# VectorE's corrections, gate products and normalisations: behind the sums or directly behind a scan

**Trace summary.** How to read it: one execution, slowest core, us unless ns; L and a number is a source line. 1 busy time by engine, 2 the same in 40 slices (tenths; PEclk the granted TensorE clock), 3 DMA queues, 4 the chain that set the end, 5 groups by cost and what they waited for, 6 DMA issues and landing times. The chain is left out here.

```text
span 2238.9 us, 26218 instructions
## 1 busy us (share of the span) xinstructions
PE 1670.5 (75%) x6976; PEld 1029.6 (46%) x6976; DVE 2114.1 (94%) x2239; ACT 1238.5 (55%) x1908; POOL 1437.1 (64%) x701
## 2 busy tenths in 40 slices
PE   7668667787777877778777777777877787777557
PEld 2344454353544445444454545435454444545444
DVE  4999999999999999999999998999999999999983
ACT  3656745547555574645756465463756547564321
POOL 0676865767667676666857677576775757667640
PEclk9979868989878998799888898898998889888558
DMA  3101110111111111011110111111111011101100
GB/s 113 48 27 36 34 55 30 29 43 34 53 33 34 38 44 45 27 35 43 42 40 29 42 35 40 43 29 43 37 50 34 25 44 37 43 30 35 41 19 10
DMA packets 55600, 86.72 MB, mean 39 GB/s; under 512 B 7954, under 2 KB 21522, under 8 KB 55444
## 3 DMA queue, kind: packets, MB, share of 16 engines
q1 hardware_dynamic: 55444, 84.92, 12.8%
HBM read 80.18 MB, written 4.72 MB: 38 GB/s over the span
## 5 line engine op out<-in xcount | busy, mean ns | idle before, releaser
L484 POOL TENSOR_TENSOR drive<-dtx,b_wide 128x1024 f32<-128x1024 f32 x512 | 1216.0, 2375 | 684.9 <-DVE h L748 619.8
L748 DVE TENSOR_TENSOR_SCAN h<-decay,drive 128x1024 f32<-128x1024 f32 x512 | 1165.7, 2277 | 15.3 <-issue 9.9
L518 ACT ACTIVATE decay<-dt,a_neg 128x511 f32<-128x511 f32 x1024 | 662.8, 680 | 709.6 <-DVE h L748 702.5
L612 PE MATMUL h_t<-ident,h 128*128 128x128 f32 x4096 | 696.2, 310 | 417.3 <-DVE acc L772 389.0
L612 PEld LDWEIGHTS h_t<-ident,h 128*128 128x128 f32 x4096 | 522.8, 158 | 787.6 <-DVE acc L772 484.0
L772 DVE SCALAR_TENSOR_TENSOR acc<-h_t,c_nat,acc 128x512 f32<-128x512 f32 x1020 | 705.0, 730 | 11.9 <-PE h_t L612 11.5
L650 PE MATMUL banks<-x_in,conv_diag 128*128 128x512 f32 x512 | 257.8, 625 | 12.5 <-ACT xc L555 9.9
L650 PEld LDWEIGHTS banks<-x_in,conv_diag 128*128 128x128 f32 x512 | 93.8, 202 | 97.5 <-issue 77.9
L650 PE MATMUL banks<-normed_t,w_gate 128*128 128x512 f32 x192 | 110.4, 695 | 21.6 <-ACT sp_e L580 20.8
L650 PE MATMUL banks<-w_down,hidden 128*128 128x256 f32 x384 | 112.3, 448 | 16.8 <-DVE hidden L871 12.9
L650 PE MATMUL banks<-normed_t,w_up 128*128 128x512 f32 x192 | 106.6, 679 | 15.2 <-ACT hidden L598 15.2
(11 more groups left out here) (82 smaller groups left out, 1236.3 us busy)
## 6 DMA issues: line engine op xcount, KB each, us to landing
b_wide<-b_rows SPq DMA_DIRECT2D x256, 256.0 KB, 3.1
x<-in_u SPq DMA_DIRECT2D x16, 512.0 KB, 4.8
out<-x SPq DMA_DIRECT2D x16, 256.0 KB, 2.3
w_in<-in_in_proj_w SPq DMA_DIRECT2D x1, 1024.0 KB, 5.9
acc<-in_w_gate SPq DMA_DIRECT2D x1, 768.0 KB, 5.8
acc<-in_w_up SPq DMA_DIRECT2D x1, 768.0 KB, 8.0
hidden<-in_w_down SPq DMA_DIRECT2D x1, 768.0 KB, 9.6
w_out<-in_out_proj_w SPq DMA_DIRECT2D x1, 512.0 KB
```

Of the source, the lines that this page charges most:

```text
L484: pool.tensor_tensor(drive[:, at:at + 2, :], dtx[:, r, j:j + 2, :], b_wide[:, step % RING, :].unsqueeze(1).broadcast_to([P, 2, L]), ALU.mu ...
L518: act.activation(decay[:, slot % RING, lo:lo + L - 1], dt[:, r, j, lo:lo + L - 1], ACT.Exp, scale=a_neg[:, r, j, n:n + 1]).then_inc(decay_ ...
L612: last = pe.transpose(h_t[:, number % 2, j * P:(j + 1) * P], h[:, step % 2, j, t * P:(t + 1) * P], ident[:, :])
L748: dve.tensor_tensor_scan(pair(h[:, step % 2], j), pair(decay, bank), pair(drive, bank), 0.0, ALU.mult, ALU.add).then_inc(scan_made, 2)
```

**Timings so far.**

| what | value |
| --- | --- |
| time, median of 3 | 2239.13 us (2238.47 to 2245.37) |
| profiled execution | 2241.17 us, span 2238.9 us |
| VectorE (DVE) busy | 2114.1 us, 94% |
| TensorE (PE) busy | 1670.5 us, 75% |
| GpSimd (POOL) busy | 1437.1 us, 64% |
| ScalarE (ACT) busy | 1238.5 us, 55% |
| scans, L748 | 512 of 2277 ns, 1165.7 us |
| sums, L772 | 1020 of 730 ns (overlapping), 705.0 us |
| drives, L484 | 512 of 2375 ns, 1216.0 us |

**Task.**

```python
def _ssm_scan(x, dt, A, Bm, Cm, D, z):            # per direction, 512 channels, 16 states
    def step(h, inp):
        x_t, dt_t, B_t, C_t = inp
        dA = jnp.exp(dt_t[:, :, None] * A[None])
        h = dA * h + (dt_t * x_t)[:, :, None] * B_t[:, None, :]
        y = jnp.einsum('bdn,bn->bd', h, C_t) + D * x_t
        return (h, y)
    ...
    return ys.swapaxes(0, 1) * jax.nn.silu(z)

def _branch(x_in, z, ...):
    xc = silu(causal_conv(x_in)); proj = xc @ xp_w.T
    dt, Bm, Cm = jnp.split(proj, [64, 80], axis=-1)
    dt = jax.nn.softplus(dt @ dt_w.T + dt_b)
    return _ssm_scan(xc, dt, -jnp.exp(A_log), Bm, Cm, Dp, z)

x = x + _layernorm((y_fwd + y_bwd) @ out_proj_w.T)      # of _layernorm(x)
x = x + _layernorm((silu(n @ wg.T) * (n @ wu.T)) @ wd.T)  # n = _layernorm(x)
```

**Change tried.** VectorE's pieces of five names (the softplus corrections of both directions, the gate products, the normalisations of x and x1; not their statistics) get the even slot that follows in place of the odd one. In an even slot the pieces now come between the scan and the slot's sum; in an odd slot they stay behind the sum. So the order of a pair becomes scan, moved pieces, sum, sum, other pieces. The lists of the other engines are unchanged.

```diff
+BEHIND_SCAN = ('dt_fwd', 'dt_bwd', 'gate', 'norm_in', 'norm_x1')
...
-                mine.append((min((slot + by_name.get(name, lag)) // 2 * 2 + 1, SLOTS - 1), name, arg, whose, part))
+                behind_scan = engine == "dve" and not part and name in BEHIND_SCAN
+                mine.append((min((slot + by_name.get(name, lag)) // 2 * 2 + 1 + behind_scan, SLOTS - 1), name, arg, whose, part))
...
-def walk(eng, engine, unit, piece, drain):
+def walk(eng, engine, unit, piece, drain, after=lambda row, slot: None):
...
         for slot in range(SLOTS):
             unit(row, slot)
+            if slot % 2:
+                after(row, slot)
             for _, name, arg, whose, part in (x for x in lists[engine] if x[0] == slot):
                 if whose != NEXT or following:
                     piece(row + whose, name, arg, part)
+            if slot % 2 == 0:
+                after(row, slot)
...
             def unit(row, slot):
                 if slot % 2 == 0:
                     scan(row, slot)
+
+            def after(row, slot):
                 step, t = divmod(slot - J, J)
                 if step >= 0:
                     accumulate(row, step, t)
...
-            walk(dve, "dve", unit, piece, drain)
+            walk(dve, "dve", unit, piece, drain, after)
```

**Estimate beforehand.** The prediction took VectorE, busy for 94% of the span, to bound the kernel. It summed 2239 - 65 + 16 = 2190 us for the likeliest case, about 2230 if the drive gets in, with a range of 2170 to 2233 us.

**After the run.** Change in run time: +0.72%.

| kernel | time, median | ratio to before, 95% interval |
| --- | --- | --- |
| before | 2239.13 us (5 runs, 2235.94 to 2245.37) | |
| after | 2256.97 us (5 runs, 2253.29 to 2257.69) | 1.0072 [1.0054, 1.0090] |

A forecast was written before the change was run, and what follows sets the result against it.

The forecast's parts named there:

- VectorE bounds the kernel: Whole kernel: VectorE is busy for 94% of the span, so what moved pieces gain or lose is kernel time.
- The correction finds GpSimd idle directly behind the next scan: Softplus corrections on VectorE: GpSimd's drive there is already made and the next dt product waits for the correction; 0.68 us each.
- The forecast gain of 48.6 us: Softplus corrections no longer waiting for the drive's end: 92.1 - 64 x 0.68 = 48.6 us, counted as gained.
- some 10 us, a guess: Loss from later dt products, delaying ScalarE's next softplus and decays, and from later transposes on TensorE: some 10 us.
- VectorE keeps its turn through all four instructions of a set: Gate and normalisation sets starting just ahead of a drive: 16 us more gained, held a little likelier than the drive getting in.
- a loss of 34 us over all 21 sets: Gate and normalisations, if the drive gets in behind the first: each set in the loop waits some 2.36 us, not 0.8.
- The sum, 2239 - 65 + 16: Likeliest case for the whole kernel: time before, less 65 us of drive waits in corrections, gate and normalisations, plus 16: 2190 us.
- a drive that gets in: Case where GpSimd's drive enters behind the first instruction of each gate or normalisation set: kernel at about 2230 us.
- The strongest way to slower: Corrections too meet a full drive, 0.68 + 2.36 us in place of 1.44: 96 us over 60, near 2370 us; slower, chance 0.08.

**Why the prediction was wrong.**

The main cause: the corrections, moved behind the scan, did become 45.5 us cheaper (92.1 to 46.6 us), and idle time of VectorE took it back. In the forward stretch, the end of each row, where the forward softpluses of the next row are made, ScalarE can't start a softplus before GpSimd's `dt` has read the one before, and that `dt` waits for the correction; the decays of the coming scans stand behind that softplus in ScalarE's order. With the correction behind a scan that itself waits for those decays, this ring of waits got longer: in each of the rows 2 to 7 the scan that waits came 1.0 us later, and the softplus after the next correction 3.3 us later, counted from a scan of the same row ahead of them. The scans and the resets of `decay` in front of some of them were preceded by 38.8 us more of idle time (45.0 + 16.8 in place of 15.3 + 7.7). A second pair of buffers, with which ScalarE may run one softplus ahead of `dt`, gave 2211.62 us in place of 2256.97 with all pieces in their moved places; the same buffers in the old order gave 2237.65. What made the result slower than before, rather than equal, were the gate and the normalisations, whose instructions come in sets of four: with the corrections alone behind the scan the kernel took 2239.08 us, with those sets there as well 2256.97.

Point by point:

- *VectorE bounds the kernel, so what its pieces gain is time of the kernel, as long as no other engine becomes late.* The condition failed. In the forward stretch ScalarE sets the pace: a scan there stood idle for 1.4 us in each of seven rows before already, in the trace that the prediction was made from. A shorter correction ahead of that scan can only lengthen its wait.
- *The correction finds GpSimd idle directly behind the next scan and takes 0.68 us.* Right: its median fell from 1.83 to 0.67 us. The forecast gain of 48.6 us became 45.5; the last forward correction of each row still took 1.1 or 1.2 us.
- *Later dt products keep ScalarE's softplus and decays waiting, and later transposes TensorE: some 10 us, a guess.* This is the step that failed. The mechanism was named but not worked out, and its size was wrong: VectorE's idle time grew by 48 us, 38.8 of it before the scans and their resets. What the guess missed is that the correction now waits for a scan, and that scan for decays which ScalarE makes only behind the very softplus that is to be corrected. With the backward corrections alone moved the kernel took 2211.23 us and the scans' idle time stayed at 14.8 us (15.3 before), so the loss is one of the forward stretch. What differs there in the traces is a convolution's Silu between two table loads, some 3.3 us in one row (819.56 to 822.84 us), that stands between a softplus and the next decays; no run isolates that.
- *VectorE keeps its turn through all four instructions of a set, held a little likelier.* Wrong; the drive gets in behind the first. Each gate set beside a drive takes 4.62 us in place of 3.4 to 3.7, each set for x1 3.4 in place of 2.4. For that case the prediction had a loss of 34 us over all 21 sets. It came out as 14.4 us for gate and x1, and the sets for x even gained 5.4, because six of the seven met no drive any more (1.4 us each in place of 2.4). That holds only with the corrections moved: with the sets alone behind the scan the same six took 4.3 us each, and the kernel 2283.69 us.
- *The sum, 2239 - 65 + 16.* Its last term should have been the 10 us of the guess; a slip of 6 us, small beside the 38 us by which the guess was short. For a drive that gets in, the same terms give 2239 - 48.6 + 34 + 10 = 2234 us, just outside the range of 2170 to 2233, and not about 2230. Measured were 2256.97 us, so that case too was short, by 23 us.
- *The strongest way to slower: the correction meets a full drive.* It didn't, with a median of 0.67 us; the way that came true was the one entered as a small term.

Here is the timeline of one gate set after with the drive that it meets, and of the last gate set of the kernel, behind the last drive (each set's four products are merged into one line):

```profile
855.62 4.62 DVE L847 TENSOR_TENSOR acc<-acc,z 128x512 f32<-128x512 f32 x4
...
855.85 2.64 POOL L490 TENSOR_TENSOR drive<-dtx,b_wide 128x1024 f32<-128x1024 f32 x1 [0.84 <-DVE h L754]
...
2184.97 2.50 DVE L847 TENSOR_TENSOR acc<-acc,z 128x512 f32<-128x512 f32 x4
```

Beside the drive the set loses 4.62 - 2.50 = 2.1 us, nearly a drive's length; its second product took 2.83 us in place of 0.68. What stays open: the products into `hidden` wait 8 us longer with the sets moved than with the corrections alone (33.6 against 25.3 us, for TensorE). The later gate and x1, for which TensorE waits, may be the reason; no run isolates it.

**What to carry to other kernels.**

Before an instruction is moved behind a larger one on a busy engine, follow who waits for its result, engine by engine in program order, until the chain comes back to the busy engine; if it comes back as an input of the very instruction it was moved behind, or of the next of its kind, the delay is paid at each turn, as it was here in the forward stretch. An engine that is 94% busy on average can still be the one that waits in a stretch, and there shorter work of that engine buys nothing. When such a move does shorten the work itself, look first for the single buffer that closes the ring: here a second one turned a loss of 0.7% into a gain of 1.3%.

**What the runs showed of the hardware.**

VectorE's corrections and gate products, which read two operands from SBUF, and GpSimd's drives ran one after the other by whole instructions, and the one that started first went first. In the kernel before, a correction that started 1.1 us into a drive took 1.83 us and ended 0.56 us behind the drive's end. Another, which started 0.2 us ahead of a drive, took 0.80 us, and that drive 2.81 in place of 2.36. In a set of back-to-back instructions VectorE does not keep the turn: the drive that started 0.23 us behind a gate set lasted 2.64 us, so it came in behind the first product, and the set lost 2.1 us. All seven gate sets beside a drive took the same 4.62 us.

The sums, which read one operand from PSUM, were not held up: in the trace after, the 416 that lay inside a drive took 739 ns on average, and the 41 with nothing on GpSimd beside them 738. The normalisations in SBUF, which read one tensor, were held up (2.43 us in place of 0.40 for the second of a set), those in a PSUM bank not (0.54 us with GpSimd busy beside them, 0.55 without).

The Trainium skill, "SBUF — State Buffer", section "Who interferes with whom", says that a VectorE instruction with two SBUF inputs contends with a GpSimd instruction that reads SBUF, that the first to issue holds the shared pair of ports for its whole instruction, and that one with at most one SBUF input outside the two-port modes doesn't contend. This case's trace agrees for the corrections, the gate products and the sums, with the numbers above. Whether the normalisations in SBUF ran in a two-port mode no run here shows.
